# A graph network kernel: 128 rows in each indirect write, and the first ranks at two steps a set

## What was changed

Each indirect write covers 128 partitions rather than 125. The row numbers of the last three partitions are made once, by an iota, and point behind the slots, where room is made for them. The steps of the first group's ranks are done two a set for the first ten sets. The numbers of tiles by stage are raised.

```diff
-    slots = nc.dram_tensor("slots", (SLOT_ROWS + PN * T, ROW), F32, kind="Internal").ap()
+    slots = nc.dram_tensor("slots", (SLOT_ROWS + P * T, ROW), F32, kind="Internal").ap()
...
                     link(nc.gpsimd.memset(aggT[:], 0.0))
+                    link(nc.gpsimd.iota(rows_i[:], [[1, T]], base=SLOT_ROWS, channel_multiplier=T))
...
                 pool.indirect_dma_start(
-                    slots, bass.IndirectOffsetOnAxis(ap=rows_i[0:TILE, j:j + 1], axis=0),
-                    row_stage[s % 2][0:TILE, k, :], None).then_inc(scatter.scattered[s], 16)
+                    slots, bass.IndirectOffsetOnAxis(ap=rows_i[:, j:j + 1], axis=0),
+                    row_stage[s % 2][:, k, :], None).then_inc(scatter.scattered[s], 16)
...
+                EARLY_SETS = PREFIX_AT // 2
...
+                def rank_steps_of(s):
+
+                    g, i = divmod(s, GROUP_SETS)
+                    if g:
+                        return [(g, i)]
+                    if i < EARLY_SETS:
+                        return [(0, 2 * i), (0, 2 * i + 1)]
+                    return [(0, i + EARLY_SETS)]
+
                 def part_of_set(s):
 
-                    g, i = divmod(s, GROUP_SETS)
+                    g, i = rank_steps_of(s)[0]
...
                                 weighted_hots(s)
-                                rank_edges(*divmod(s, GROUP_SETS))
+                                for step in rank_steps_of(s):
+                                    rank_edges(*step)
...
-        UNTIL = (170, 206, 264, 296, 356, 400)
+        UNTIL = (188, 228, 293, 328, 393, 441)
```

More of the change, by code:

```diff
@@ L98, in program @@
     assert (T - PART_FIRST[NPARTS - 1]) * C2 <= BANK and D["edge_rows"].shape == (P, T, ROW)
-    assert 2 * GROUP_MOST * C2 * 2 <= C * 2 * F * 4 and PART_TILES * TILE < OWN and SLOT_ROWS + PN * T < 1 << 24
+    assert 2 * GROUP_MOST * C2 * 2 <= C * 2 * F * 4 and PART_TILES * TILE < OWN and SLOT_ROWS + P * T < 1 << 24
     ROOT_F = math.sqrt(F)
```

## What the kernel has to compute

```python
# x: (3125, 96); src, dst: (100000,); dst is sorted
h = relu(layernorm(x))
x = x + L0(h)        # h @ W, rows h[src] * edge_weight summed by dst, bias, layernorm
h = relu(layernorm(x))
x = x + L1(h)        # two convolutions with degree norms
h = relu(layernorm(x))
# L2: edge_input = [h[src], edge_attr_32]
#     messages = gelu(edge_input @ mW1 + mb1) @ mW2 + mb2
#     gates = sigmoid(gelu(edge_input @ gW1 + gb1) @ gW2 + gb2)
#     segment_sum(messages * gates, dst), then an update MLP and a layernorm
x = x + L2(h)
h = relu(layernorm(x))
# L3: gelu(h @ W_pre + b_pre)[src] * edge_attr_96, segment_sum by dst, an MLP
x = x + L3(h)
```

## Baseline

| | |
|---|---|
| Median of 3 runs | 2202.53 us (2200.47 to 2210.4) |
| The profiled execution, and its span | 2208.53 us, 2206.9 us |
| PE, DVE, ACT, POOL busy | 79%, 70%, 37%, 57% |
| Indirect writes on POOL (line 1034) | 800, 1152.9 us busy, 1441 ns each |
| Idle time of POOL just before them | 272.4 us |
| Large matmul groups of the message pass (lines 1911, 1919, 1932) | 2352, 2350 and 2350 |
| Lots of the message pass | 147 |

### Profiler output for the unedited kernel

How to read it: one execution, slowest core, us unless ns; L and a number is a source line. 1 busy time by engine, 2 the same in 40 slices (tenths; PEclk the granted TensorE clock), 3 DMA queues, 4 the chain that set the end, 5 groups by cost and what they waited for, 6 DMA issues and landing times. The chain is left out here.

```text
span 2206.9 us, 50936 instructions
## 1 busy us (share of the span) xinstructions
PE 1736.8 (79%) x18502; PEld 1572.7 (71%) x18502; DVE 1534.3 (70%) x3762; ACT 807.4 (37%) x1694; POOL 1258.2 (57%) x996
## 2 busy tenths in 40 slices
PE   0699999998369349532999999999555947999996
PEld 0588888887368249431888888888544647999995
DVE  7888979886613523361888888888544557999992
ACT  1577777775200010031666666666322420000001
POOL 2228888885877577586888888888886100000000
PEclk9999999999579569765999999999777857999996
DMA  2658787785468449125999999898655107999990
GB/s 64 266 203 303 259 286 273 265 285 185 166 217 294 162 139 365 43 79 165 265 274 268 267 273 266 261 271 270 174 170 146 44 0 278 383 381 375 371 342 25
DMA packets 193035, 503.36 MB, mean 228 GB/s; under 512 B 67731, under 2 KB 71731, under 8 KB 181386
## 3 DMA queue, kind: packets, MB, share of 16 engines
q1 hardware_dynamic: 114084, 329.77, 44.6%
q0 software_dynamic: 70768, 106.18, 16.1%
q10 hardware_dynamic: 7920, 64.00, 7.7%
HBM read 341.59 MB, written 157.38 MB: 226 GB/s over the span
## 5 line engine op out<-in xcount | busy, mean ns | idle before, releaser
L1034 POOL DMA_INDIRECT slots<-row_stage,rows_i x800 | 1152.9, 1441 | 272.4 <-issue 227.0
L1988 ACT ACTIVATE m_both<-ps,unpower 128x1536 f32<-128x1536 f32 x147 | 226.6, 1541 | 82.1 <-PE ps L1919 82.1
L1932 PE MATMUL ps<-t,m_both 128*97 128x80 f32 x2350 | 243.1, 258 | 2.3 <-DVE t L2043 2.3
L1265 PE MATMUL ps<-hot_cd,hot_src 125*128 125x300 f16 (+2 forms) x800 | 221.6, 277 | 16.2 <-DVE hot_low L1132 14.6
L2134 PE MATMUL ps<-p_hot,p_msg 128*96 128x80 f32 x2350 | 228.6, 250 | 4.2 <-DVE p_msg L2171 3.8
L1932 PEld LDWEIGHTS ps<-t,m_both 128*97 128x97 f32 x2350 | 221.2, 171 | 12.1 <-DVE t L2043 2.4
L1394 PE MATMUL ps<-step_blocks,store 125*96 125x200 f16 x2000 | 180.3, 251 | 59.8 <-PEq L314 48.8
L1919 PE MATMUL ps<-store,m_sel 125*128 125x192 f16 x2350 | 223.0, 249 | 0.0
L1394 PEld LDWEIGHTS ps<-step_blocks,store 125*96 125x96 f16 x2000 | 177.6, 123 | 62.8 <-issue 62.8
L1267 PE MATMUL ps<-hot_cd,hot_high 125*128 125x300 f16 (+2 forms) x800 | 221.0, 276 | 0.0
L1269 PE MATMUL ps<-hot_cd,hot_low 125*128 125x300 f16 (+2 forms) x800 | 221.0, 276 | 0.0
(11 more groups left out here) (271 smaller groups left out, 2783.3 us busy)
## 6 DMA issues: line engine op xcount, KB each, us to landing
slots<-clear SPq DMA_DIRECT2D x147, 520.0 KB, 5.8
pairs<-slots SPq DMA_DIRECT2D x108, 520.0 KB, 6.6
row_stage<-in_edge_rows POOLq DMA_DIRECT2D x46, 1105.0 KB
m_rows<-slots SPq DMA_DIRECT2D x93, 520.0 KB
p_rows<-slots SPq DMA_DIRECT2D x93, 520.0 KB, 6.4
m_src<-src_rows SPq DMA_DIRECT2D x147, 256.0 KB
p_src<-src_rows SPq DMA_DIRECT2D x147, 256.0 KB
step_blocks<-blocks ACTq DMA_DIRECT2D x30, 1250.0 KB, 8.7
```

The source lines that it names most:

```text
L1034: pool.indirect_dma_start(slots, bass.IndirectOffsetOnAxis(ap=rows_i[0:TILE, j:j + 1], axis=0), row_stage[s % 2][0:TILE, k, :], None).then ...
L1265: pe.matmul(window(bank), hot_src[r][:, k, :], cells, start=(k == COVER[0]), stop=(k == COVER[-1]))
L1932: mm = pe.matmul(ps[0:F1, SCATTER_BANK + s % 2, 0:WIN_PART], both[i % 3][:, k, 0, :], hot[i % 3][:, k, :], start=(c == 0), stop=(c == C - 1))
L1988: nc.scalar.activation(both[i % 3][:].rearrange("p (q g) b f -> p q (g b) f", g=2)[:, :, :, 0:F], ps[:, 0:Q, 0:4 * F].rearrange("p q (g f) ...
```

## Timing with the edit

The kernel now needs 4.8% less time.

The changed kernel takes 2097.18 us (median of 4 runs, 2095.71 to 2099.07) beside 2201.5 us for the kernel before on the same chip: 104.3 us less, a ratio of 0.9519 with a 95% interval of 0.9492 to 0.9546.

What follows compares the result with a forecast made beforehand. GpSimd's serial scatter of 800 indirect writes was taken as the bound. Earlier start and moved tiles give 70 us, less 10 for longer earlier stages; with the 128 rows' help, likeliest 80 us less: 2122 us, range 2085 to 2165.

Steps and rivals of the forecast that it cites:

- the earlier start: Scatter: starts ten sets sooner at about 2.5 us a set, 25 us, less a few for doubled rank steps on VectorE.
- the moved tiles: 41 tiles go ahead of layer 2's message pass; the 359 left take 613 us, the pass ending near 1670 us.
- the 128 rows: Indirect writes: fewer stalls, then the scatter no longer limits and about 90 us go; some 20 us of the forecast.
- The scatter limits the kernel: Layer 2's message pass: waits for GpSimd's 800 serial writes; at most about 95 us there, perhaps 10 in the tail before.
- the old pace: Message pass: 400 tiles in 683 us, 1.71 us each, taken over for the 359 tiles that remain.
- The price of the earlier stages: Stages ahead of the message pass: they grow by some 10 us, taken off the 70 us gain.
- the forecast's ceiling: Most there is to gain: about 95 us in the message pass and perhaps 10 more in the tail before it.
- The pace of the write: Message pass: what 128 rows do to the time per tile decides the rest; about 90 us go if the scatter stops limiting.
- stalls like one of 5.65 us: GpSimd's indirect writes: fewer such long ones expected with 128 rows in each.
- An even division over 16 engines: Indirect writes: 128 rows divide evenly over 16 DMA engines and 125 don't, hence fewer stalls.
- The other side: Indirect writes: more rows and engines make each 4% longer, 0.07 us on 800, 56 us; about 2234 us; slower 0.07.

## Afterwards

### Why the prediction was right in its total and wrong in its terms

The forecast was 2122 us in a range of 2085 to 2165 us; 2097.2 us was measured. That the total came out so near is in part luck: the forecast had 60 us from the earlier start and the moved tiles and 20 us from the 128 rows, where these parts alone bring 50.7 and 122.5 us, and 104.3 us together.

**The scatter limits the kernel: right.** The forecast said that GpSimd's 800 indirect writes, 1.44 us each and 0.30 us apart, set the end of the message pass, and that the pass without that wait would be about 95 us shorter, with perhaps 10 us more in the tail. Measured: the loads' waits for slot writes went from 117 us to none, the pass got 88 us shorter, and what lies ahead of it 27 us shorter.

**Which part brings it: wrong.** The forecast took 70 us, at the old pace, for the earlier start (25 us) and 41 tiles moved ahead of the pass, 10 us off for longer earlier stages, and let the 128 rows add some 20 us. The main cause is the write: with 128 rows in each write and nothing else changed, the kernel took 2080.5 us, 122.5 us less than before, while with the early ranks and the moved tiles but 125 rows it took 2152.3 us, 50.7 us less. The two don't add: both take away the same wait, and once the write is short, GpSimd is done at 1538 us, 89 us ahead of the first work behind the pass at 1627 us, even with the scatter starting late and 400 tiles left to it. The early start itself came as forecast, 20.7 us sooner in the ranks; added to the shorter write with the old numbers of tiles, it gave 2083.7 us beside 2080.5 us, no gain.

**The price of the earlier stages: the sign was wrong.** The forecast let them grow by some 10 us. They shrank by 27 us. Some 18 us of it lie in the three tails between the passes, which end only when GpSimd has issued its tiles: from the first write in a tail to the first one behind it they took 219 us in all before and 201 us after, with 11 tiles more. The other 9 us lie in the first stage and the two block passes, and no run shows why. With the 128-row write alone the first lot came 39 us sooner than before and the pass was 89 us shorter, so the forecast's ceiling, 95 us in the pass and 10 us ahead of it, was too low in the part ahead. Putting more tiles into the tails was a loss: with the old numbers of tiles the changed kernel took 2083.7 us instead of 2097.2 us, as the first lot came 9.6 us sooner and the pass stayed as long. So the kernel as changed gives back 11 to 14 us of what its write gains. With writes of 125 rows the first lot did come 8 us later than before, as the forecast's own 10 us for the old pace has it, and the 2142 us that its terms give at that pace stand beside 2152.3 us measured.

**The pace of the write: the term that was mis-sized.** The forecast expected fewer stalls like one of 5.65 us and named no shorter time for a write that nothing disturbs. The writes of over 3 us went from 20 with 108 us in all to 16 with 80 us, 28 us. The larger part is the undisturbed write, from 1.19 to 0.97 us, 0.22 us on 800 writes or 176 us of the 227.5 us that the writes lost.

**The reason for it: half right.** An even division over 16 engines was the reason given. The times go by the largest number up to 16 that divides the rows: 120 rows (15) took 0.99 us and 110 rows (11) 0.99 us, like 128 rows with 0.97 us, but 125 rows (5) 1.19 us and 124 rows (4) 1.32 us. (The kernels with 124, 120 and 110 rows leave out 1, 5 and 15 edges of each tile; their other work has the same number of matmuls.) The Trainium skill has this rule in "DMA: Bandwidth & Descriptors", under "Why a DMA increments its semaphore by 16 and not by 1": the descriptor generator takes the largest k up to 16 that divides the slowest dimension of both sides, some direct copies excepted. By that rule 125 rows go to 5 engines and 128 to 16, and the packet sizes of these traces agree (five packets of one row a write with 125 rows, none with 128). Since 110 to 128 rows on fewer engines are also more rows for each engine (8, 8, 10, 25 and 31 from the shortest write to the longest), these runs don't tell the two apart.

**The other side.** A write made 4% longer by more rows and more engines was given as the way to 2234 us; its 0.07 us is 4% of a write with its gap, 1.74 us, and 5% of the write. It became 19% shorter undisturbed. How steep that slope is was seen with 124 rows: 0.13 us more on each undisturbed write, and 122 us more for the kernel in a single run of each.

### What to carry to other kernels

Look at how the row count of a repeated indirect write divides before counting its rows: padding 125 rows to 128 with rows that nobody reads made each write a fifth shorter, and dropping one row to 124 made it a tenth longer. When two changes attack one wait, time each alone, since here the second brought 51 us alone and nothing on top of the first. And when a resource stops limiting, undo what was arranged for its scarcity: tiles moved ahead into stages that wait for them now cost 11 to 14 us. In the changed kernel GpSimd stands idle for 63 us at the end of the first stage and for 24 and 36 us at the end of the two block passes, so tiles of the tails might move there; no run tried it.

### What the runs showed of the hardware

The length of an indirect write on GpSimd goes by how the rows are dealt to the DMA engines, as the packet sizes give it, and not by the bytes: 0.97 us for 66.6 KB on 16 engines with 8 rows each, 1.32 us for 64.5 KB on 4 with 31 each. The gap of 0.30 us between two writes stayed the same in all runs. Whether the longer instruction is spent in making descriptors or in waiting for room in fewer queues is not told apart by these runs. In the message pass, where the DMA engines are 93% busy from 1100 to 1200 us, the whole of the writes' pace went from 1.70 us a tile (400 tiles from 1019.6 to 1701.1 us) to 1.40 us with 128 rows (359 tiles from 992.6 to 1495.2 us), and to 1.93 us with 124 (400 tiles from 1036.1 to 1809.9 us).
